# Attention layer with a routed expert layer on one core: expert blocks taken from three lists computed on chip, and the second norm moved to VectorE

## The chip, the cores and the metric

The kernel runs on 1 core of a Trainium2 chip. The metric is device time in microseconds (us). A core has TensorE (PE, with its weight loads PEld), VectorE (DVE), ScalarE (ACT), GpSimd (POOL) and SyncE (SP, which here only issues DMAs). Each runs its own instructions in program order and waits on semaphores.

## The reference, cut to what matters

```python
x = x + attention(layernorm(x))          # x: 4 batches x 1024 tokens x 128
# attention: q = x Wq, k = x Wk, v = x Wv; softmax(q k^T) * 1/sqrt(128), times v
scores = softmax(xn @ w_router + b_router)           # xn = layernorm(x), E = 8 experts
prob, expert = max(scores), argmax(scores)           # one expert for each token
h = relu(xn @ w1[expert] + b1[expert])               # 128 -> 256
x = x + (h @ w2[expert] + b2[expert]) * prob         # 256 -> 128
```

All data is float32.

## The kernel before, in words

The 4096 tokens are 8 groups of 512 (T = 4 tiles of 128). Step i of a pipeline works on four groups at once: logits and softmax of group g = i, the transposed probabilities and the mix with the values of p = i - 1, the output projection, second norm, router and scatter of r = i - 2, and the first norm of k = i + 2. Steps 2 to 5 are the body of a hardware loop, the others are written out. TensorE's order in a step is `transposes(c)` of the probabilities into the two banks `ps_t`, `mix(c)` into `ps_u`, `logits(j)` into `ps_s`, with `attend`, `queries`, `transpose_xn2`, `router` and `count` of other groups between them. The bank `ps_m` is shared in turn: `queries` writes it and VectorE reads it last (`q_lo_of`), and `transpose_xn2` waits for `q_lo` before it writes there. Step 8 holds only the last mix (p = 7), and step 9 the routing of the last group.

The second norm of group r: VectorE makes x1 (`residual`) and its mean and variance (`stats2_of`); GpSimd makes the scale and shift in four operations (`rsqrt`, L360 to L367), queued behind the scatters of group r - 1; ScalarE applies them (`norm2`, four activations, L734). TensorE transposes the result (L973) and multiplies it by the router (L979). VectorE picks the expert (`choose`, from L569), TensorE counts the tokens of each expert (`count`), and VectorE gives each token a row of the DRAM table `expert_rows` (`place_rows`, twenty small operations; `position`, L642, is the sixteenth). Blocks of 128 table rows are given out to experts as they fill, so that every block has one expert. There are 39 blocks. GpSimd scatters the rows of a group by four indirect DMAs (L432).

The expert phase walks the 39 blocks. SyncE waits until all scatters have landed and then loads the blocks in table order into a ring of 12, which lies in the memory of `probs`. TensorE waits for the third scatter of the last group, runs 56 dummy transposes (`keep_warm(WARM_TABLE)`, L895) and then for each turn a: transpose of block a (L1070), `up` of block a - 1 (L1077), `down` of block a - 2 (L1085), a register load of the block's expert. ScalarE copies the transposed block (L856) and applies relu (L862). VectorE copies the expert's w1 with its bias (`weights_of`, L709), adds b2 (L716) and combines with x1 (L719) for block a - 3, then loads the next expert number into a register (`TENSOR_LOAD`, L286). Transposed blocks, `up` and `down` have two PSUM banks each. GpSimd scatters each finished block to `out` by one indirect DMA (L459), each in its turn.

A dependence in this program is always a semaphore: an operation adds 1 (a DMA 16) and another engine waits for a count. An engine that waits holds back everything behind it.

## Time and profile before

| | us |
|---|---|
| median of 3 runs | 262.93 (261.85 to 263.9) |
| the profiled execution, its own time | 261.99 |
| its span in the trace | 260.3 |
| PE busy, of the span | 227.2 |
| DVE busy | 158.6 |
| ACT busy | 143.3 |
| POOL busy | 106.4 |

The span is what the trace covers; the time of the same execution is 1.7 us longer. PE's busy time is modelled, so a busy PE is not a PE at its peak. The page also cuts the span into 40 slices and gives for each the busy share of the engines and the clock that was granted to TensorE.

### The profile page before, as it was taken

The page shows a single profiled execution, that of the slowest core. Times are in us where ns is not written, and L with a number is a line of the kernel's source. Part 1 is how long each engine was busy: PE and PEld are TensorE (multiplying, and loading weights), DVE is VectorE, ACT ScalarE, POOL GpSimd, SP SyncE. Part 2 cuts the span into 40 slices and gives each one's busy share as a digit, 9 for nine tenths or more (in the row PEclk, how much of TensorE's full clock was granted, in tenths as well). Part 3 has the DMA queues.
Part 4 walks back from the last instruction along what each step waited for, and adds up shares of the span by engine and source line. Part 5 has one row for each costly group of instructions (what it writes and reads, how often), then busy time and mean ns, then how long its engine had stood idle before and what let it go on. Part 6 is the DMA issues. An engine that isn't in the chain of part 4 may idle for free.

```text
span 260.3 us, 5269 instructions
## 1 busy us (share of the span) xinstructions
PE 227.2 (87%) x1374; PEld 174.6 (67%) x1374; DVE 158.6 (61%) x590; ACT 143.3 (55%) x344; POOL 106.4 (41%) x183
## 2 busy tenths in 40 slices
PE   5989999999999999999999999971359999999910
PEld 5767666677676677676776776551358998998810
DVE  3587353768767859758658657336420678877720
ACT  2546565686685686586575565442101776676600
POOL 3850110411720730830801701704550477777770
PEclk9999999999999999999999999997559999999975
DMA  4999960001200211200211200200215555546200
GB/s 120 303 356 398 329 136 3 34 8 44 82 0 1 82 40 40 82 0 4 82 40 40 84 0 1 82 0 4 82 49 156 148 164 145 171 123 176 84 4 0
DMA packets 18759, 24.05 MB, mean 92 GB/s; under 512 B 4541, under 2 KB 14016, under 8 KB 18736
## 3 DMA queue, kind: packets, MB, share of 16 engines
q1 hardware_dynamic: 14672, 12.22, 16.9%
q0 software_dynamic: 4064, 11.56, 12.4%
q8 instruction: 10, 0.16, 0.3%
q14 instruction: 13, 0.11, 0.1%
HBM read 10.12 MB, written 12.01 MB: 85 GB/s over the span
## 4 chain that ended last, share of the span: by engine, by line
PE 70%; DVE 10%; issue 6%; POOL 5%; ACT 3%; DMA 1%; DVEq 1%; POOLq 1%; ACTq 0%
PE ps_u L949 18%; PE ps_s L924 17%; PE ps_t L936 9%; PE ps_s L1077 6%; PE ps_t L1085 4%; PE ps_s L895 3%; PE ps_m L979 3%; PE ps_m L961 2%; PE ps_m L887 2%; PE ps_m L973 2%; POOL expert_rows L432 2%; DVE probs L719 2%; POOL out L459 1%; DVE neg_max L528 1%; DVE probs L716 1%
## 5 line engine op out<-in xcount | busy, mean ns | idle before, releaser
L949 PE MATMUL ps_u<-probsT,values 128*128 128x512 f32 x128 | 65.6, 598 | 0.7 <-ACT probsT L781 0.7
L924 PE MATMUL ps_s<-keysT,qT 128*128 128x512 f32 (+1 forms) x192 | 54.3, 419 | 1.6 <-DVE keysT L503 1.0
L432 POOL DMA_INDIRECT expert_rows<-pay,position x32 | 32.2, 1007 | 49.0 <-DVE scan L649 40.4
L781 ACT COPY probsT<-ps_t 128x512 f32<-128x512 f32 x56 | 31.9, 584 | 31.3 <-PE ps_t L936 31.3
L772 ACT ACTIVATE probs<-ps_s,neg_max 128x1024 f32<-128x1024 f32 x32 | 35.8, 1117 | 20.9 <-DVE neg_max L528 10.5
L528 DVE TENSOR_REDUCE neg_max<-ps_s 128x1 f32<-128x1024 f32 x32 | 39.1, 1224 | 12.3 <-PE ps_s L924 11.5
L459 POOL DMA_INDIRECT out<-probs x39 | 38.0, 975 | 20.2 <-DVE probs L719 10.1
L924 PEld LDWEIGHTS ps_s<-keysT,qT 128*128 128x128 f32 x192 | 34.9, 188 | 13.8 <-issue 5.3
L936 PEld LDWEIGHTS ps_t<-ident,probs 128*128 128x128 f32 x256 | 30.7, 140 | 14.8 <-issue 8.1
L936 PE MATMUL ps_t<-ident,probs 128*128 128x128 f32 x256 | 37.2, 273 | 0.0
L862 ACT ACTIVATE probs<-ps_s,probs 128x128 f32<-128x128 f32 x78 | 24.4, 363 | 13.1 <-PE ps_s L1077 13.0
L709 DVE COPY probs<-w_sb 128x258 f32 x39 | 15.1, 388 | 20.5 <-DMA probs<-expert_rows 10.1
L1077 PE MATMUL ps_s<-probs 128*128 128x128 f32 x156 | 26.2, 291 | 0.8 <-ACT probs L856 0.4
L1085 PE MATMUL ps_t<-w_sb,probs 128*128 x156 | 24.3, 278 | 0.4 <-ACT probs L862 0.4
L1077 PEld LDWEIGHTS ps_s<-probs 128*128 128x128 f32 x156 | 20.4, 190 | 3.9 <-issue 2.8
L949 PEld LDWEIGHTS ps_u<-probsT,values 128*128 128x128 f32 x128 | 20.0, 191 | 3.0 <-issue 2.0
L895 PE MATMUL ps_s<-ident 128*128 128x128 f32 x106 | 15.7, 316 | 6.6 <-POOLq L437 5.0
L1085 PEld LDWEIGHTS ps_t<-w_sb,probs 128*128 128x128 f32 x156 | 20.5, 192 | 0.7 <-issue 0.5
L360 POOL TENSOR_SCALAR rstd<-mv 128x4 f32<-128x4 f32 x16 | 3.7, 233 | 42.0 <-DVE mv L479 41.1
L895 PEld LDWEIGHTS ps_s<-ident 128*128 128x128 f32 x106 | 14.7, 166 | 6.6 <-issue 5.0
L362 POOL TENSOR_TENSOR rstd<-rstd,minus_half 128x4 f32<-128x4 f32 x16 | 16.8, 1047 | 1.3
L734 ACT ACTIVATE pay<-pay,shift,rstd 128x128 f32<-128x128 f32 x32 | 13.2, 488 | 5.5 <-POOL shift L367 5.5
(109 smaller groups left out, 284.4 us busy)
## 6 DMA issues: line engine op xcount, KB each, us to landing
probs<-expert_rows SPq DMA_DIRECT2D x39, 130.0 KB, 2.3
expert_rows<-pad_rows POOLq DMA_DIRECT2D x1, 2600.0 KB, 20.1
expert_rows<-pad_rows POOLq DMA_DIRECT2D x1, 2470.0 KB, 12.1
values<-xn SPq DMA_DIRECT2D x8, 256.0 KB, 2.3
w_sb<-in_L_ffn_w SPq DMA_DIRECT2D x1, 1024.0 KB, 20.1
w_sb<-in_L_ffn_w SPq DMA_DIRECT2D x2, 512.0 KB, 20.4
out<-probs POOLq DMA_INDIRECT x39, 2.4
x_all<-in_L_attn_x SPq DMA_DIRECT2D x2, 256.0 KB, 3.1
```

What stands on the lines that cost most here:

```text
L432: pool.indirect_dma_start(out=table[:, :], out_offset=bass.IndirectOffsetOnAxis(ap=position[:, s, j:j + 1], axis=0), in_=pay[:, s, j, :], ...
L459: pool.indirect_dma_start(out=out_rows, in_=block_out[a % RING], in_offset=None, out_offset=bass.IndirectOffsetOnAxis(ap=block_in[a % RING ...
L528: dve.tensor_reduce(out=neg_max[:, s, j:j + 1], in_=ps_s[j % 2][:, :], axis=AX.X, op=ALU.max, negate=True).then_inc(max_ready, 1)
L772: act.activation(probs_tile(s, j), ps_s[j % 2][:, :], ACT.Exp, bias=neg_max[:, s, j:j + 1], accum_out=row_sum[:, s, j:j + 1]).then_inc(exp ...
L781: act.copy(probsT[:, c % 2, :], ps_t[c % 2][:, :]).then_inc(pT_copied[c % 2], 1)
L862: last = act.activation(hiddenT[a % 2][:, c * P:(c + 1) * P], ps_up(a)[:, c * P:(c + 1) * P], ACT.Relu, bias=block_w1[a % 2][:, H + c:H + ...
L895: pe.transpose(bank[:, 0:P], ident[:, :], ident[:, :])
L924: last = pe.matmul(ps_s[j % 2][:, h * G:(h + 1) * G], qT[:, s, qh, j * P:(j + 1) * P], keysT[:, kh, bass.ds(b * N + h * G, G)], start=(n = ...
L936: last = pe.transpose(ps_t[c % 2][:, j * P:(j + 1) * P], probs_tile(q, j)[:, c * P:(c + 1) * P], ident[:, :])
L949: pe.matmul(ps_u[:, :], values[:, c, :], probsT[:, c % 2, :], start=(c == 0), stop=(c == KC - 1)).then_inc(mixed, 1)
L1077: last = pe.matmul(ps_up(a)[:, c * P:(c + 1) * P], block_w1[a % 2][:, c * P:(c + 1) * P], block_T[a % 2], start=True, stop=True)
L1085: last = pe.matmul(ps_down(a), hiddenT[a % 2][:, c * P:(c + 1) * P], w2_sb[:, bass.ds(expert, 1), c, :].rearrange("p a d -> p (a d)"), sta ...
```

## The change

- Every engine's pipeline is written out, with no hardware loop.
- The second norm: VectorE adds epsilon to the variance (`var2`), GpSimd only raises it to the power -1/2, and VectorE applies it (`norm2`, four operations behind `row_max(g, 1)`).
- The block buffers have memory of their own, and the ring is 16 deep.
- The order of the blocks is computed on chip. A block is final when it is full, or when nothing more will come. Three lists hold 13, 8 and 18 blocks: the first after group 4, the second after group 6, the third after group 7. For each, VectorE computes which blocks are final and not yet taken (`note_open_blocks`, `order_blocks`), SyncE writes the list to DRAM and reads it back as one row, and loads each block at a register's address.
- The end is one written order. On TensorE the first block's transpose stands behind the last mix and the router of group 6, three more turns of the expert phase (`moe(1)` to `moe(3)`) stand among the routing of group 7, and `keep_warm(WARM_TABLE)` is gone.
- In the expert phase the transposed block and `down` have one PSUM region each, and VectorE finishes block a - 2 in turn a, where it finished block a - 3.
- GpSimd scatters the output of block 0 ahead of the scatters of group 7.

```diff
-    RING = 12
+    RING = 16
+    full = lambda r: -(-(G * (r + 1) - E * (P - 1)) // P)
+    STAGES = ((GROUPS - 4, full(GROUPS - 4)), (GROUPS - 2, full(GROUPS - 2) - full(GROUPS - 4)),
+              (GROUPS - 1, BLOCKS - full(GROUPS - 2)))
...
-        ps_in = lambda a: (ps_u, ps_m)[a % 2][:, 0:P]
-        ps_up = lambda a: ps_s[a % 2][:, 0:H]
-        ps_down = lambda a: ps_t[a % 2][:, 0:D]
+        ps_in = ps_s[0][:, 0:P]
+        ps_up = lambda a: (ps_s[0][:, G:G + H], ps_s[1][:, 0:H])[a % 2]
+        ps_down = ps_s[1][:, G:G + D]
...
+            for n, (r, count) in enumerate(STAGES):
+                lo, hi = FIRST[n], FIRST[n + 1]
+                sp.wait_ge(ordered, n + 1)
+                sp.dma_start(block_order[lo:hi, :], order_i[0:count, n:n + 1],
+                             allow_slow_non_contiguous=True).then_inc(order_out[n], 16)
+                sp.wait_ge(order_out[n], 16)
+                sp.dma_start(order_row[0:1, lo:hi], block_order[lo:hi, :].rearrange("n c -> c n"),
+                             allow_slow_non_contiguous=True).then_inc(order_in[n], 16)
+                sp.wait_ge(order_in[n], 16)
...
+                for a in range(lo, hi):
+                    which = nc.values_load_multi_w_load_instructions(
+                        order_row[0:1, a:a + 1], engines=[mybir.EngineType.SP], min_val=0, max_val=BLOCKS - 1,
...
+                    if a >= RING:
+                        sp.wait_ge(b_out[a % RING], 16 * (a // RING))
...
+                    sp.dma_start(block_in[a % RING], rows).then_inc(b_in[a % RING], 16)
...
-                rsqrt(mv2[:, :, :], rstd2[:, :], shift2[:, :], (scale2, 4 * r))
+                pool.tensor_tensor(rstd2[:, :], var2[:, :], minus_half[:, :], ALU.pow).then_inc(scale2, 1)
...
+            scale_x1(LAST - 1)
+            number_rows(LAST - 1)
+            scale_x1(LAST)
+            scatter_rows(LAST - 1)
+            scatter_outputs(0, 1)
+            number_rows(LAST)
+            scatter_rows(LAST)
+            scatter_outputs(1, BLOCKS)
...
+            def norm2(r):
+                s = r % 2
+                dve.wait_ge(scale2, r + 1)
+                for j in range(T):
+                    dve.tensor_scalar(pay[:, s, j, 0:D], pay[:, s, j, D:2 * D], mv2[:, j, 0:1], rstd2[:, j:j + 1],
+                                      ALU.subtract, ALU.mult).then_inc(xn2_ready, 1)
...
+                if n < len(STAGES) - 1:
+                    after_ordering()
+                    ordering_step(tt(at_end[:, :, :], block_end[:, :].unsqueeze(2).to_broadcast([P, BLOCKS, E]),
+                                     open_end[:, n, :].unsqueeze(1).to_broadcast([P, BLOCKS, E]), ALU.is_equal))
+                    after_ordering()
+                    ordering_step(dve.reduce_sum(is_open[:, :], at_end[:, :, :], axis=AX.X))
...
+                ordering_step(dve.tensor_tensor_scan(up_to[:, :], every[:, :], free[:, :], 0.0, ALU.mult, ALU.add))
...
+                if r == STAGES[0][0]:
+                    note_open_blocks(0)
+                    order_blocks(0)
...
+            choose(LAST - 1)
             dve.wait_ge(experts_in, 16 * (2 + 2 * HC))
...
+            moe(0)
+            residual(LAST)
+            stats2_of(LAST)
+            moe(1)
+            probability(LAST - 1)
+            place_rows(LAST - 1, 0)
+            norm2(LAST)
+            place_rows(LAST - 1, 1)
+            note_open_blocks(1)
+            moe(2)
+            choose(LAST)
+            probability(LAST)
+            moe(3)
+            place_rows(LAST, 0)
+            place_rows(LAST, 1)
+            order_blocks(1)
+            moe(4)
+            moe(5)
+            order_blocks(2)
+            for a in range(6, BLOCKS + 2):
+                moe(a)
...
+            mix(LAST, 5)
+            transpose_xn2(LAST - 1)
+            transposes(LAST, 7)
+            mix(LAST, 6)
+            mix(LAST, 7)
+            router(LAST - 1)
+            moe(0)
+            attend(LAST)
+            count(LAST - 1)
+            moe(1)
+            moe(2)
+            transpose_xn2(LAST)
+            moe(3)
+            router(LAST)
+            count(LAST)
+            for a in range(4, BLOCKS + 2):
+                moe(a)
```

How the written order moves work is seen at three places. First VectorE, between the last operations of `place_rows` for group 6 and `choose` for group 7, before (`pick` guards `choose`, `b_relu` and `b_down` the expert phase):

```order
L644 TENSOR_TENSOR moved<-over,delta 128x8
L645 SCALAR_TENSOR_TENSOR cap<-scan,need 128x8
L648 TENSOR_TENSOR nxt<-nxt,moved 128x8 [waits route]
L649 TENSOR_TENSOR scan<-scan 128x1
L655 TENSOR_REDUCE exp_sum<-exps 128x4 [waits exps_ready]
L657 RECIPROCAL pay<-exp_sum 128x4 [waits prob_ready]
L569 TENSOR_TENSOR logit<-ps_m,br_rep 128x32 [waits logit_psum]
```

and now:

```order
L659 TENSOR_TENSOR nxt<-nxt,moved 128x8 [waits route]
L660 TENSOR_TENSOR scan<-scan 128x1
L683 TENSOR_TENSOR open_end<-nxt,cap 128x8 [waits route]
L685 SCALAR_TENSOR_TENSOR open_end<-cap,open_end 128x8 [waits ordering]
L687 COPY allocated<-scan 128x1
L285 TENSOR_LOAD block_in2 [waits b_in2]
L727 ISA [waits b_relu]
L727 COPY block_w10<-w1_sb 128x258
L734 ISA [waits b_down]
L734 TENSOR_TENSOR block_y0<-ps_s1,b2_rep 128x128
L737 SCALAR_TENSOR_TENSOR block_out0<-block_y0,block_in0 128x128 [waits b_biased]
L579 TENSOR_TENSOR logit<-ps_m,br_rep 128x32 [waits logit_psum]
```

Between the two stand three small operations on the open blocks, the w1 copy of turn 2, and the finish of block 0, and the `exp_sum` pair has gone ahead.

Second TensorE, from the last scores of group 6 to the count of group 7, before (L973 is `transpose_xn2`, L979 `router`, L993 the first of `count`):

```order
L993 MATMUL ps_m<-chosen_b,before 128x8
L990 MATMUL ps_m<-chosen_b,ones 128x8 x4
L973 MATMUL ps_m<-ident,pay 128x128 [waits counts_ready,q_lo,x1_ready,xn2_ready]
L973 MATMUL ps_m<-ident,pay 128x128 x3
L979 MATMUL ps_m<-wr_sb,xn2T 128x8 [waits xn2T_ready]
L979 MATMUL ps_m<-wr_sb,xn2T 128x8 x3
L993 MATMUL ps_m<-chosen_b,before 128x8 [waits chosen_ready,pick]
```

and now (L1033 is `transpose_xn2`, L1063 to L1078 are turn 3 of the expert phase, L1039 is `router`):

```order
L1033 MATMUL ps_m<-ident,pay 128x128 [waits q_lo,counts_ready,x1_ready,xn2_ready]
L1033 MATMUL ps_m<-ident,pay 128x128 x3
L1063 MATMUL ps_s0<-ident,block_in3 128x128 [waits b_xT,b_in3]
L1070 MATMUL ps_s0<-block_T0,block_w10 128x128 [waits b_relu,b_w1,b_xT]
L1070 MATMUL ps_s0<-block_T0,block_w10 128x128
L1078 ISA [waits b_biased,b_relu]
L1078 MATMUL ps_s1<-w2_sb,hiddenT1 128x128
L1078 ISA
L1078 MATMUL ps_s1<-w2_sb,hiddenT1 128x128
L285 TENSOR_LOAD block_in3 [waits b_in3]
L1039 MATMUL ps_m<-wr_sb,xn2T 128x8 [waits xn2T_ready]
L1039 MATMUL ps_m<-wr_sb,xn2T 128x8 x3
```

The transpose of block 3, `up` of block 2 and `down` of block 1 now stand ahead of the last router.

Third VectorE in the steady part of the expert phase, two turns before:

```order
L286 TENSOR_LOAD probs [waits b_in4]
L709 ISA [waits b_relu]
L709 COPY probs<-w1_sb 128x258
L716 ISA [waits b_down]
L716 TENSOR_TENSOR probs<-ps_t1,b2_rep 128x128
L719 SCALAR_TENSOR_TENSOR probs<-probs 128x128 [waits b_biased]
L286 TENSOR_LOAD probs [waits b_in5]
L709 ISA [waits b_relu]
L709 COPY probs<-w1_sb 128x258
L716 ISA [waits b_down]
L716 TENSOR_TENSOR probs<-ps_t0,b2_rep 128x128
L719 SCALAR_TENSOR_TENSOR probs<-probs 128x128 [waits b_biased]
```

and now:

```order
L285 TENSOR_LOAD block_in11 [waits b_in11]
L727 ISA [waits b_relu]
L727 COPY block_w11<-w1_sb 128x258
L734 ISA [waits b_down]
L734 TENSOR_TENSOR block_y1<-ps_s1,b2_rep 128x128
L737 SCALAR_TENSOR_TENSOR block_out9<-block_y1,block_in9 128x128 [waits b_biased]
L285 TENSOR_LOAD block_in12 [waits b_in12]
L727 ISA [waits b_relu]
L727 COPY block_w10<-w1_sb 128x258
L734 ISA [waits b_down]
L734 TENSOR_TENSOR block_y0<-ps_s1,b2_rep 128x128
L737 SCALAR_TENSOR_TENSOR block_out10<-block_y0,block_in10 128x128 [waits b_biased]
```

The rows are the same; the addition of b2 now always reads `ps_s1`, where it read `ps_t0` and `ps_t1` in turn, and it is for the block whose `down` stands in the same turn of TensorE.

## Rows read from the trace of the kernel before

**Rows 1.** The page, part 1: busy time, share of the span, instructions

```profile
PE 227.2 (87%) x1374; PEld 174.6 (67%) x1374; DVE 158.6 (61%) x590; ACT 143.3 (55%) x344; POOL 106.4 (41%) x183
```

**Rows 2.** One line, the output scatters, and what GpSimd idled for before

```profile
L459 POOL DMA_INDIRECT out<-probs x39: 969/972/1072, 204.3 to 253.0; - x39
...
  DVE probs L719: 10.1, 6
```

**Rows 3.** Timeline (start us, us, engine, line, operation): GpSimd after the last mix

```profile
190.94 1.04 POOL L432 DMA_INDIRECT expert_rows<-pay,position  x1 [4.07 <-DVE scan L649]
...
204.27 0.97 POOL L459 DMA_INDIRECT out<-probs  x1 [8.47 <-DVE probs L719]
```

**Rows 4.** Timeline, step 5 around the second norm

```profile
109.14 1.04 POOL L362 TENSOR_TENSOR rstd<-rstd,minus_half 128x4 f32<-128x4 f32 x1
...
111.22 0.69 DVE L507 TENSOR_TENSOR qT<-ps_m,qT 128x512 fp32r<-128x512 f32 x1 [1.48 <-ACT qT L752]
...
112.77 0.14 PEld L973 LDWEIGHTS ps_m<-ident,pay 128*128 128x128 f32 x1 [0.37 <-ACT pay L734]
```

**Rows 5.** The existing norm on VectorE, one line

```profile
L497 DVE TENSOR_SCALAR xn<-x_all,rstd,shift x8: 340/342/347, 7.2 to 19.5; 128x128 f32<-128x128 f32 x8
```

**Rows 6.** Timeline, step 7: VectorE, ScalarE and TensorE

```profile
142.30 1.23 DVE L528 TENSOR_REDUCE neg_max<-ps_s 128x1 f32<-128x1024 f32 x1 [0.39 <-PE ps_s L924]
...
151.73 0.43 PEld L973 LDWEIGHTS ps_m<-ident,pay 128*128 128x128 f32 x4 [0.60 <-ACT pay L734]
```

**Rows 7.** Timeline, step 8 (last mix), TensorE

```profile
170.18 0.42 PEld L973 LDWEIGHTS ps_m<-ident,pay 128*128 128x128 f32 x4 [1.55 <-ACT pay L734]
```

**Rows 8.** Timeline, from the last mix to the last scatters

```profile
173.39 0.19 DVE L569 TENSOR_TENSOR logit<-ps_m,br_rep 128x32 f32<-128x32 f32 x1 [5.08 <-PE ps_m L979]
...
174.72 1.12 DVE L553 SCALAR_TENSOR_TENSOR pay<-ps_s,weight,x_all 128x128 f32<-128x128 f32 x4
...
176.66 0.41 DVE L479 BATCH_NORM_AGGREGATE mv<-stats 128x2 f32<-128x6 f32 x4
...
182.96 1.87 PE L979 MATMUL ps_m<-wr_sb,xn2T 128*128 128x8 f32 x8 [0.68 <-ACT xn2T L837]
...
184.87 0.19 DVE L569 TENSOR_TENSOR logit<-ps_m,br_rep 128x32 f32<-128x32 f32 x1 [4.37 <-PE ps_m L979]
...
187.10 0.17 DVE L611 TENSOR_TENSOR need<-counts,cap 128x8 f32<-128x8 f32 x1 [0.51 <-ACT counts L803]
...
189.75 0.17 DVE L642 CAST position<-place 128x4 int32<-128x4 f32 x1
```

**Rows 9.** 1 us stretches: PE, PEld, DVE, ACT, POOL busy, PEclk, DMA, GB/s

```profile
178.00:179.00 1.00, 0.00 (x0) 0.00 (x0) 0.83 (x6) 0.00 (x0) 0.92 (x2) 0.85 0.00 0
...
195.00:196.00 1.00, 1.00 (x8) 1.00 (x7) 0.00 (x0) 0.00 (x0) 0.81 (x1) 0.62 0.38 133
```

**Rows 10.** Timeline, expert blocks: VectorE and TensorE in step, and at the end

```profile
215.35 0.46 DVE L709 COPY probs<-w_sb 128x258 f32 x1 [0.23 <-issue]
...
215.89 0.52 PEld L1077 LDWEIGHTS ps_s<-probs 128*128 128x128 f32 x4 [0.19 <-issue]
...
216.05 0.35 DVE L719 SCALAR_TENSOR_TENSOR probs<-probs 128x128 f32<-128x128 f32 x1
...
216.33 0.53 PEld L1085 LDWEIGHTS ps_t<-w_sb,probs 128*128 128x128 f32 x4
...
216.60 0.49 DVE L709 COPY probs<-w_sb 128x258 f32 x1 [0.20 <-issue]
...
248.04 0.52 PEld L1085 LDWEIGHTS ps_t<-w_sb,probs 128*128 128x128 f32 x4 [0.54 <-issue]
...
248.90 0.29 DVE L716 TENSOR_TENSOR probs<-ps_t,b_rep 128x128 f32<-128x128 f32 x1 [0.39 <-PE ps_t L1085]
```

**Rows 11.** One line: copies of an expert's w1

```profile
L709 DVE COPY probs<-w_sb x39: 294/387/579, 200.3 to 246.0; 128x258 f32 x39
```

**Rows 12.** The page, part 6: KB each, median us from issue to landing

```profile
probs<-expert_rows SPq DMA_DIRECT2D x39, 130.0 KB, 2.3
```

More of the change, by code:

```diff
@@ new lines, in _, with step @@
+            stats1_of(2)
+            row_max(0, 0)
+            row_max(0, 1)
+            q_lo_of(1)
+            norm_rows(2)
+            row_max(0, 2)
+            row_max(0, 3)
+            xT_lo_of(2)
+            dve.wait_ge(router_in, 32)
+            dve.wait_ge(consts, CONSTS)
+            def step(i):
+                g, p, r, k, u = parts(i)
+                row_max(g, 0)
+                weights(p)
+                if r is not None:
+                    residual(r)
+                    stats2_of(r)
+                row_max(g, 1)
+                if r is not None:
+                    norm2(r)
@@ L696, in step @@
+                row_max(g, 2)
+                evacuate(p, 6)
+                if r is not None:
+                    choose(r)
+                row_max(g, 3)
+                if r is not None:
+                    probability(r)
+                    place_rows(r, 0)
                 if k is not None:
                     xT_lo_of(k)
-                if r is not None and not is_last_mix(g, p):
-                    place_rows(r, s, 1)
-            pipeline(dve, step)
-            dve.wait_ge(experts_in, 16 * (2 + 2 * HC))
@@ new lines, in _ @@
+            for i in range(1, GROUPS):
+                step(i)
+            weights(LAST)
+            residual(LAST - 1)
+            stats2_of(LAST - 1)
+            norm2(LAST - 1)
+            evacuate(LAST, 6)
+            choose(LAST - 1)
+            dve.wait_ge(experts_in, 16 * (2 + 2 * HC))
+            moe(0)
[6 more added lines that the diff above has]
+            place_rows(LAST - 1, 1)
@@ new lines, in transpose_xn2, with router @@
+            def transpose_xn2(r):
+                pe.wait_ge(xn2_ready, T * r + T)
+                pe.wait_ge(x1_ready, T * r + T)
+                pe.wait_ge(q_lo, min(r + 4, GROUPS))
+                if r == LAST:
+                    pe.wait_ge(counts_ready, r)
+                for j in range(T):
+                    last = pe.transpose(ps_m[:, j * P:(j + 1) * P], pay[:, r % 2, j, 0:D], ident[:, :])
+                last.then_inc(xn2T_psum, 1)
+            def router(r):
+                pe.wait_ge(xn2T_ready, r + 1)
+                for j in range(T):
+                    last = pe.matmul(ps_m[:, j * E:(j + 1) * E], xn2T[:, j * P:(j + 1) * P], wr_sb[:, :],
+                                     start=True, stop=True)
+                last.then_inc(logit_psum, 1)
@@ new lines, in count @@
+            def count(r):
+                pe.wait_ge(pick, PICK_STEPS * r + 1)
+                pe.wait_ge(chosen_ready, r + 1)
+                for j in range(T + 1):
+                    out_j = ps_m[:, j * E:(j + 1) * E]
+                    for i in range(min(j, T)):
+                        last = pe.matmul(out_j, ones[:, :], chosen_b[:, i, :], start=(i == 0),
+                                         stop=(j == T and i == T - 1))
+                    if j < T:
+                        last = pe.matmul(out_j, before[:, :], chosen_b[:, j, :], start=(j == 0), stop=True)
+                last.then_inc(counts_psum, 1)
@@ L1025, in step @@
+                mix(p, 0)
+                if r is not None:
+                    attend(r)
+                transposes(p, 2)
+                mix(p, 1)
+                logits(g, 1)
+                transposes(p, 3)
+                mix(p, 2)
+                transposes(p, 4)
+                mix(p, 3)
                 if u is not None:
```

1052 lines of the change are left out of this document (500 added, 552 removed).

## The prediction, made before the changed kernel was run

> **What bounds the kernel now.** I began with the busy shares: TensorE is busy 227 of 260 us [rows 1]. An average over stages with different limits doesn't say what the change is worth, so the next view was the line of the output scatters: 39 indirect DMAs of 0.97 us, begun between 204.3 and 253.0, so one each (253.0 - 204.3) / 38 = 1.28 us [rows 2]. GpSimd waits for a finished block hardly at all after the first: of 10.1 us of such waits one has 8.5 [rows 2, 3]. So in the expert phase GpSimd's queue is the limit, and the end is its last scatter: 253.0 + 0.97 = 254.0, then 6.3 us to the span's end at 260.3, which I keep. Between the last group's first table scatter at 190.94 and the first output at 204.27 [rows 3] GpSimd has four scatters of work (5.1 us) and 8.2 us of nothing. That gap, which is the way through the table, is what the lists can remove. They cannot shorten the 39 scatters.
>
> The yardstick for the new end is therefore: the start of the last group's table scatters, plus 4 of them, plus the outputs still to be scattered.
>
> **Attention steps 2 to 5.** TensorE sets the pace there. Before, it waited 0.37 us for the normed rows of x1 and began their transposes at 112.77 in step 5 [rows 4]. Now GpSimd makes one operation of four: the power of 1.04 us [rows 4] can start about 0.3 earlier than its 109.14, without the addition ahead of it, and ends near 109.9. VectorE, which has come to the new `norm2`, stands still for it, and then takes four operations of 0.34 us each, overlapped to 1.1 [rows 5]: 111.0. Behind it on VectorE come the statistics of the next first norm, 1.25 us (residual's end at 174.72 + 1.12 to the aggregate's end at 176.66 + 0.41 is the same work [rows 8]), and `q_lo`, 0.69 us, which ran at 111.22 after an idle 1.48 [rows 4]: it now ends near 113.0. The transposes wait for `q_lo`, since both use `ps_m`. They start 0.2 us later than now instead of 0.4 earlier. Bounds are a loss of 0.4 and a gain of 0.4 for each step; I take +0.2, four times: +0.8. Step 6 has no next first norm: its wait of about 0.4 goes. The written-out pipeline drops the loop's boundaries; I take -0.3, between 0 and -0.5. Sum before step 7: +0.1.
>
> A rule of the Trainium skill speaks against `norm2` on VectorE. The page "SBUF — State Buffer", in its section "Who interferes with whom", says that VectorE's fast two-port operations and GpSimd lock one pair of ports against each other, and that the loser waits for the whole instruction; it names indirect DMA issue as a loser. The trace agrees on one side only: the w1 copies stretch from 0.29 to 0.58 us [rows 11] beside scatters that stay within 0.97 to 1.07 [rows 2]. By the rule a `norm2` that meets a scatter could cost its length again; by the rows it meets none, as it waits for GpSimd's power, which is queued behind the scatters.
>
> **Step 7, the first list.** `order_blocks(0)` stands on VectorE at the end of step 6. Dependent small operations cost 0.22 us each (12 between 187.10 and 189.75 [rows 8]). There are about 11 such, 2.4 us, and two over 312 elements. Their price lies between the 0.35 of 128 elements [rows 10] and the 1.23 of 1024 [rows 6]; by a line through both 0.5 each. Sum 3.4 us, against 0.39 of idle before the next `row_max` [rows 6]: VectorE is 3.0 late. ScalarE's first exponential waits for that maximum, and `evacuate(2)` is queued behind it. TensorE needs that copy at mix(2). Bounds for its stall are 0, if two logits and a transpose cover it, and all 3.0; I take the middle, 1.5, since TensorE has about that much other work in front of mix(2). Against this the wait of 0.60 for the normed rows [rows 6] goes. Net +0.9, so step 8 begins 1.0 late.
>
> **Step 8.** Before, TensorE waited 1.55 us for the normed rows of group 6 [rows 7], behind ScalarE and four GpSimd operations, themselves behind the last scatters of group 5. Now three small GpSimd operations are gone, about 1 us, and VectorE's 1.1 for four tiles replaces ScalarE's, so nearly all of the 1.55 could go; but VectorE's copy of chunk 6 is queued behind `norm2`, and mix(6) needs it. I take 1.0 as given back, which cancels the lateness. `choose(6)`, at 173.39 before [rows 8], stays where it was (bounds -1.0 and +1.0).
>
> **Routing of the last group.** Here the change puts expert work in front of the last routing. VectorE's own queue from `choose(6)` to `choose(7)`: choose 1.4, w1 copy with register load 0.6, residual and statistics 2.4 (174.72 to 177.07 [rows 8]) and the added epsilon 0.2, a copy 0.6, probability 0.4, `place_rows` 3.3 (fifteen steps of 0.22), `norm2` 1.1, open blocks 0.5, a copy 0.6: 11.1 us without a gap, to 184.5. Only then can TensorE run `up(2)`, which now stands before the last router. TensorE's clock matters here: before, it fell to 1.2 GHz at 178.8 (granted 0.85 in the stretch 178 to 179 [rows 9]), while TensorE stood idle, and rose near 195.6 [rows 9], under the 56 dummy transposes. Little work stands in the same window now, so I assume the low clock: `up` and `down`, 0.52 each at 2.4 GHz [rows 10], take 2.1, and the router 1.87 as now [rows 8]. `choose(7)` begins at 188.5, not 184.87: +3.6. Behind it VectorE does the copy of turn 3 and finishes block 1 (1.3 us) before `place_rows(7)`; before, it waited 0.8 for the counts there. The table scatters start at 190.94 + 3.6 + 0.7 = 195.3. If the clock stayed at 2.4 GHz, 2.0 us less.
>
> **End by GpSimd.** 195.3 + (4 + 38) x 1.28 = 249.0. Before: 254.0.
>
> **End by TensorE and VectorE.** After `place_rows(7)` VectorE computes list 1 (2.8 us), runs turns 4 and 5, then list 2 (1.2): turn 6's copy starts near 202.5, with three outputs ready for GpSimd, which arrives at 200.4. Then the pace. `down` has one PSUM region and VectorE finishes block a - 2 in turn a, so one loop ties two blocks: w1 copy to `up` 0.54 (215.35 to 215.89), `up` to `down` 0.44 (to 216.33), `down` to the b2 addition 0.86 (248.04 to 248.90), to the combination 0.31, combination to the next copy 0.55 (216.05 to 216.60) [all rows 10]: 2.70 us. With the median copy of 0.39 [rows 11] for the 0.46 of that row 2.63, or 1.32 a block. Bounds: 1.27 with copies at 0.29, 1.50 with copies at 0.58 and 0.4 for the register load instead of 0.23. I take 1.32, since the median is over the same mix with scatters. 202.5 + 32 x 1.32 = 244.7 for the last copy, 3.7 more to its output and 1.0 for the scatter: 249.4. This is a hair behind GpSimd, so the end is 249.4, 4.6 earlier than 254.0.
>
> **The queue of SyncE.** Each list costs two small DMAs in a row. The nearest row has 2.3 us from issue to landing [rows 12], so 4.6, and 2.3 for the block. List 2 is also queued behind the loads of blocks 16 to 20, which wait for the outputs 0 to 4 to land: the last is issued by 200.4 + 4 x 1.28 = 205.5 and lands near 208 with the same latency. Block 21 then lands near 215 and is wanted at 202.5 + 15 x 1.32 = 222. The cover is 7 us; I cost the lists on SyncE at nothing.
>
> **Sum.** The profiled execution has 261.99 with span 260.3; 4.6 less is 257.4. It lies 0.9 below the median of 262.93, so the forecast is 262.93 - 4.6 = 258.3.
>
> **Rivals.** (1) TensorE keeps 2.4 GHz through the routing, the expert work between having filled its idle time, or VectorE's detour is shorter: scatters start at 193.3 or earlier and GpSimd alone sets the end, 247. For it: four turns of matmuls where there were none. Against: they come as single turns with 2 us and more between them. Time 255.5. (2) The pace of the loop becomes the bound: it decides from about 1.46 us a block, where nothing is gained; at its upper bound of 1.50, with copies blocked by scatters and the low clock lasting two blocks longer, the last copy is at 252.5 and the end at 257 to 258, 3.5 later than before: 266.5. For it: copies of 0.46 and 0.49 in [rows 10]; against: the median. At 1.41 to 1.45 the time is within 1% of now. (3) A list comes too late and TensorE starves: the change doesn't do what it says. It takes 7 us beyond the sum of the queue's times before it costs anything, and 4 more would give 262.
>
> **Numbers.** Forecast 0.52, rival 1 0.16, pace within 1% 0.14, rival 2 beyond it 0.12, rival 3 0.06. A difference under 1% is about what can't be told from none; 1% is 260.3 and 265.6. Faster 0.68, same 0.19, slower 0.13. The forecast's own range is 256 to 260.5 (clock 2.0, steps 1.0 either way); to hold 8 in 10 it reaches from 254.5 to 264.
>
> **What would show it.** Right: `choose(7)` 3 to 4 us later after the last mix than now; no wait for a block's load; output scatters 1.28 to 1.34 apart, without the 8.5 us hole; in step 7 a wait of TensorE near mix(2). Wrong: outputs spaced 1.4 and more, TensorE at 1.2 GHz in the expert phase, waits on `b_in`, or a second norm that TensorE waits for in steps 2 to 5.

## The result, and the profile after

Over 17 runs of each kernel on one chip the changed kernel took 260.97 us in the median (258.77 to 261.92), the kernel before 263.58 (261.85 to 264.49). The ratio is 0.9908, with a 95% interval of 0.9883 to 0.9932: 2.4 us faster, where 4.6 had been forecast. A second batch gave 0.9894 (0.9853 to 0.9934). The profiled execution of the changed kernel took 260.54 us with a span of 258.8, that of the kernel before 261.99 with 260.3.

First the page of the changed kernel, part 1, and the line of its output scatters, which answer to [rows 1, 2]:

```profile
PE 230.8 (89%) x1318; PEld 174.1 (67%) x1318; DVE 174.2 (67%) x664; ACT 132.4 (51%) x312; POOL 102.2 (39%) x166
```

```profile
L456 POOL DMA_INDIRECT out<-block_out,block_in x39: 967/973/1062, 190.3 to 251.6; - x39
...
  DVE block_out L737: 12.7, 31
```

TensorE is no less busy than before. GpSimd, which before had one large hole and five short waits, 1.6 us together, now waits 31 times for VectorE's `block_out`, 12.7 us together. Its timeline (start, duration, engine, line, operation) shows where, and answers to [rows 3]:

```profile
195.73 1.04 POOL L447 DMA_INDIRECT expert_rows<-pay,position  x1 [3.96 <-DVE scan L660]
...
200.92 0.97 POOL L456 DMA_INDIRECT out<-block_out,block_in  x1 [0.30 <-issue]
...
209.84 0.97 POOL L456 DMA_INDIRECT out<-block_out,block_in  x1 [0.30 <-DVE block_out L737]
211.21 0.98 POOL L456 DMA_INDIRECT out<-block_out,block_in  x1 [0.41 <-DVE block_out L737]
212.60 0.97 POOL L456 DMA_INDIRECT out<-block_out,block_in  x1 [0.41 <-DVE block_out L737]
```

The hole of 8.5 us is gone: the fourth table scatter begins at 199.64 and the first of the remaining outputs at 200.92. But from 209.84 on the outputs are 1.39 apart, with a wait each, and the last begins at 251.57. From 211.21 that is (251.57 - 211.21) / 29 = 1.392. Before, it was 1.28. One block of the expert phase on TensorE and VectorE, and the same at the end of the run, where no w1 copy, no `up` and no transpose are left (timeline; PEld is the weight load that opens a `down`):

```profile
207.97 0.52 PEld L1078 LDWEIGHTS ps_s<-w_sb,hiddenT 128*128 128x128 f32 x4
...
208.83 0.29 DVE L734 TENSOR_TENSOR block_y<-ps_s,b_rep 128x128 f32<-128x128 f32 x1 [0.29 <-PE ps_s L1078]
...
209.16 0.35 DVE L737 SCALAR_TENSOR_TENSOR block_out<-block_y,block_in 128x128 f32<-128x128 f32 x1
209.36 0.56 PEld L1078 LDWEIGHTS ps_s<-w_sb,hiddenT 128*128 128x128 f32 x4 [0.15 <-issue]
```

```profile
248.36 0.52 PEld L1078 LDWEIGHTS ps_s<-w_sb,hiddenT 128*128 128x128 f32 x4 [0.24 <-issue]
...
249.22 0.29 DVE L734 TENSOR_TENSOR block_y<-ps_s,b_rep 128x128 f32<-128x128 f32 x1 [0.71 <-PE ps_s L1078]
...
249.75 0.52 PEld L1078 LDWEIGHTS ps_s<-w_sb,hiddenT 128*128 128x128 f32 x4 [0.87 <-issue]
```

`down` at 207.97, the b2 addition on its result 0.86 later, 0.29 of addition, and the next `down` 0.24 after its end: 1.39. At the end again 249.75 - 248.36 = 1.39, and now a wait of 0.87 stands in the row, with nothing else to do. So a loop seems to tie each block to the next through the only PSUM region of `down`; experiments 1 to 6 test it.

The steps before that, in the order of the prediction. Step 5, answering to [rows 4, 5], then the first list in step 7 with the waits of ScalarE and TensorE (at mix(2)) behind it, answering to [rows 6]:

```profile
109.77 1.08 POOL L385 TENSOR_TENSOR rstd<-var,minus_half 128x4 f32<-128x4 f32 x1
...
110.88 1.12 DVE L570 TENSOR_SCALAR pay<-pay,mv,rstd 128x128 f32<-128x128 f32 x4 [0.96 <-POOL rstd L385]
...
114.03 0.14 PEld L1033 LDWEIGHTS ps_m<-ident,pay 128*128 128x128 f32 x1 [0.24 <-issue]
```

```profile
143.69 0.48 DVE L693 TENSOR_TENSOR at_end<-block_end,open_end 128x312 f32<-128x312 f32 x1
...
146.48 1.23 DVE L525 TENSOR_REDUCE neg_max<-ps_s 128x1 f32<-128x1024 f32 x1
...
147.74 1.11 ACT L849 ACTIVATE probs<-ps_s,neg_max 128x1024 f32<-128x1024 f32 x1 [4.92 <-DVE neg_max L525]
...
149.47 1.12 PE L1011 MATMUL ps_u<-probsT,values 128*128 128x512 f32 x2 [1.07 <-ACT probsT L857]
```

Step 8, answering to [rows 7], and the routing of the last group, answering to [rows 8]:

```profile
169.95 1.12 DVE L570 TENSOR_SCALAR pay<-pay,mv,rstd 128x128 f32<-128x128 f32 x4 [2.78 <-POOL rstd L385]
...
171.12 0.42 PEld L1033 LDWEIGHTS ps_m<-ident,pay 128*128 128x128 f32 x4 [0.89 <-DVE pay L570]
...
174.89 0.19 DVE L579 TENSOR_TENSOR logit<-ps_m,br_rep 128x32 f32<-128x32 f32 x1 [3.23 <-PE ps_m L1039]
```

```profile
180.30 0.68 PE L1070 MATMUL ps_s<-block_T,block_w 128*128 128x128 f32 x4 [2.26 <-DVE block_w L727]
...
189.13 0.19 DVE L579 TENSOR_TENSOR logit<-ps_m,br_rep 128x32 f32<-128x32 f32 x1 [3.10 <-PE ps_m L1039]
...
194.59 0.17 DVE L653 CAST position<-place 128x4 int32<-128x4 f32 x1
```

The granted clock, answering to [rows 9] (stretches of 1 us; PEclk is the third number from the end):

```profile
181.00:182.00 1.00, 0.58 (x4) 0.29 (x3) 0.86 (x6) 0.63 (x2) 0.00 (x0) 0.57 0.00 0
...
201.00:202.00 1.00, 1.00 (x8) 1.00 (x7) 0.90 (x5) 0.41 (x2) 0.89 (x1) 0.69 0.37 133
```

Worked out from the mixed stretches, TensorE ran at 1.2 GHz (0.50) from 178.7 to 195.8 before and from 181.1 to 201.6 now, and at 2.4 GHz on either side, until the last blocks were through.

**Two traces do not start alike.** Near 6 us both kernels run 18 dummy transposes on TensorE. They took 2.13 us in the profiled execution of the kernel before and 4.05 in that of the changed kernel, the pace of 2.4 and of 1.2 GHz: the 56 such transposes of the kernel before start 0.21 us apart while 0.50 is granted (to 195.8) and 0.11 apart after it.

```profile
6.09 2.13 PE L895 MATMUL ps_s<-ident 128*128 128x128 f32 x18
```

```profile
6.22 4.05 PE L981 MATMUL ps_s<-ident 128*128 128x128 f32 x18
```

It is no effect of the change. In the fourteen traces of the changed kernel and its variants that follow below they took 2.13 us six times and 3.47 to 4.05 eight times, and 3.53 in a variant of the kernel before. I call 2.13 the short start and 4.05 the long one; five traces lie between, at 3.47 to 3.65. Whatever follows is shifted: `choose(0)` began at 55.95 to 56.20 after the short start and at 57.85 to 58.06 after the long one. Below, times of different traces are therefore compared as distances, from `choose(6)` on above all.

### The profile page after: what moved, and what is told of

Read it like the earlier page. It is cut to its first block, busy times and chain, and to the rows that moved or that the text cites. A ratio compares the mean times of both kernels' runs of the same rounds, so it can differ in the third digit from the quotient of the medians.

```text
span 258.8 us, 4844 instructions
## 1 busy us (share of the span) xinstructions
PE 230.8 (89%) x1318; PEld 174.1 (67%) x1318; DVE 174.2 (67%) x664; ACT 132.4 (51%) x312; POOL 102.2 (39%) x166
## 4 chain that ended last, share of the span: by engine, by line
PE 75%; DVE 10%; issue 6%; POOL 2%; ACT 2%; DMA 1%; SPq 1%; POOLq 0%; DVEq 0%; ACTq 0%
PE ps_u L1011 18%; PE ps_s L991 16%; PE ps_s L1078 9%; PE ps_t L1000 9%; PE ps_s L1070 8%; PE ps_s L1063 3%; PE ps_m L1039 3%; PE ps_m L973 2%; DVE neg_max L525 2%; PE ps_m L1021 2%; PE ps_m L1033 2%; PE ps_s L981 1%; POOL expert_rows L447 1%; PE ps_m L966 1%; DMA wv_sb<-in_L_attn_Wv 1%
## 5 line engine op out<-in xcount | busy, mean ns | idle before, releaser
L991 PE MATMUL ps_s<-keysT,qT 128*128 128x512 f32 x192 | 54.2, 419 | 1.2 <-DVE keysT L516 0.6
L456 POOL DMA_INDIRECT out<-block_out,block_in x39 | 38.0, 975 | 15.2 <-DVE block_out L737 12.7
L1070 PE MATMUL ps_s<-block_T,block_w 128*128 128x128 f32 x156 | 28.2, 307 | 9.8 <-issue 4.8
L894 ACT ACTIVATE hiddenT<-ps_s,block_w 128x128 f32<-128x128 f32 x78 | 24.4, 364 | 22.1 <-PE ps_s L1070 22.1
L1070 PEld LDWEIGHTS ps_s<-block_T,block_w 128*128 128x128 f32 x156 | 22.0, 204 | 11.6 <-issue 8.6
L1078 PE MATMUL ps_s<-w_sb,hiddenT 128*128 x156 | 28.6, 309 | 0.7 <-DVE block_y L734 0.7
L1078 PEld LDWEIGHTS ps_s<-w_sb,hiddenT 128*128 128x128 f32 x156 | 21.9, 202 | 5.3 <-issue 3.9
L734 DVE TENSOR_TENSOR block_y<-ps_s,b_rep 128x128 f32<-128x128 f32 x39 | 11.3, 291 | 11.9 <-PE ps_s L1078 11.5
L727 DVE COPY block_w<-w_sb 128x258 f32 x39 | 11.9, 305 | 6.0 <-issue 2.4
L737 DVE SCALAR_TENSOR_TENSOR block_out<-block_y,block_in 128x128 f32<-128x128 f32 x39 | 13.7, 352 | 1.4
```

Of the source, the lines that this page charges most:

```text
L456: pool.indirect_dma_start(out=out_rows, in_=block_out[a % RING], in_offset=None, out_offset=bass.IndirectOffsetOnAxis(ap=block_in[a % RING ...
L737: dve.scalar_tensor_tensor(block_out[o % RING], block_y[o % 2], rows[:, C_PROB:C_PROB + 1], rows[:, D:2 * D], ALU.mult, ALU.add).then_inc( ...
L894: last = act.activation(hiddenT[h % 2][:, c * P:(c + 1) * P], ps_up(h)[:, c * P:(c + 1) * P], ACT.Relu, bias=block_w1[h % 2][:, H + c:H + ...
L991: last = pe.matmul(ps_s[j % 2][:, h * G:(h + 1) * G], qT[:, g % 2, qh, j * P:(j + 1) * P], keysT[:, kh, at:at + G], start=(n == 0), stop=( ...
L1070: last = pe.matmul(ps_up(h)[:, c * P:(c + 1) * P], block_w1[h % 2][:, c * P:(c + 1) * P], block_T[h % 2], start=True, stop=True)
L1078: last = pe.matmul(ps_down, hiddenT[d % 2][:, c * P:(c + 1) * P], w2_sb[:, bass.ds(expert_at[d], 1), c, :].rearrange("p a d -> p (a d)"), ...
```

## The experiments

The changed kernel is called C. All ratios are to the kernel before, with 95% intervals. 

**1. Two regions for `down`.**

```diff
-ps_down = ps_s[1][:, G:G + D]
+ps_down = lambda a: (ps_s[1][:, G:G + D], ps_t[1][:, 0:D])[a % 2]
-    wait(pe, b_biased, d)
+    wait(pe, b_biased, d - 1)
```

> The changed kernel, but `down` alternates between two PSUM regions (block d waits for the b2 addition of block d - 2, no longer of d - 1). Theory A, the single region is a loop of one block (down to addition 0.86, addition 0.29, back to the next down 0.24: 1.39): the outputs come 1.28 to 1.33 apart instead of 1.39, the end is that of GpSimd's queue or of the loop over two blocks, 2.0 to 3.5 us earlier; ratio to the kernel before 0.977 to 0.984. Rival B, the pace is set by the two-block loop through the w1 copy, or by register loads and handoffs: still 1.37 to 1.40 apart, ratio 0.989 to 0.992.

Measured: 257.14 us, ratio 0.9763 (0.9726 to 0.9800), 3.8 us faster than C by the medians, a little more than the 2.0 to 3.5 expected. GpSimd's line and timeline:

```profile
L456 POOL DMA_INDIRECT out<-block_out,block_in x39: 971/972/992, 188.3 to 247.4; - x39
...
  issue: 10.4, 34
  DVE block_out L737: 2.4, 4
```

```profile
209.09 0.97 POOL L456 DMA_INDIRECT out<-block_out,block_in  x1 [0.30 <-issue]
...
247.38 0.97 POOL L456 DMA_INDIRECT out<-block_out,block_in  x1 [0.30 <-issue]
```

(247.38 - 209.09) / 30 = 1.276, and the waits for `block_out` fell from 31 to 4. Theory A holds and B falls.

**2. The same, and block a - 3 finished in turn a** from turn 7 on, on VectorE (`o = a - 3`).

> As the run with two regions, and from turn 7 on VectorE finishes block a - 3 in turn a, as the kernel before did, so that the loop w1 copy, up, down, addition, copy ties three blocks instead of two. If that loop of about 2.65 us was the next bound (1.32 a block), this is 0.5 to 1.5 us faster than the run with two regions alone and outputs are 1.28 apart; if GpSimd's queue already was the bound there, the two agree within 0.3 us and the ratio is 0.976 to 0.980.

Measured: 257.10 us, 0.9758 (0.9720 to 0.9796), equal to experiment 1. With two regions GpSimd's queue was already the bound.

**3. The same question from the other side: one region in the kernel before.**

```diff
-ps_down = lambda a: ps_t[a % 2][:, 0:D]
+ps_down = lambda a: ps_t[0][:, 0:D]
-    wait(pe, b_biased, a - 1)
+    wait(pe, b_biased, a)
```

> The kernel before with one PSUM region for `down` instead of two (block a waits for the b2 addition of block a - 1), nothing else. Theory A, the loop down, addition, next down takes 1.39 us a block wherever there is one region: outputs 1.39 apart instead of 1.28, 38 x 0.115 = 4.4 us later, ratio 1.014 to 1.018. Rival, the 1.39 comes from something else of the changed kernel (block loads through registers, single region for the transposed block, finishing block a - 2 in turn a): spacing stays 1.28, ratio 0.998 to 1.002.

Measured: 272.73 us, ratio 1.0379 (1.0332 to 1.0426), more than expected. At the end, where no copies are left, the loop of 1.39 shows as in C (timeline of `down`):

```profile
260.07 0.52 PEld L1085 LDWEIGHTS ps_t<-w_sb,probs 128*128 128x128 f32 x4 [0.21 <-issue]
...
261.46 0.52 PEld L1085 LDWEIGHTS ps_t<-w_sb,probs 128*128 128x128 f32 x4 [0.87 <-issue]
```

Over the whole phase the outputs are (263.28 - 206.77) / 37 = 1.53 apart. From 237 to 258 they mostly alternate between 1.39 and about 1.65, and VectorE's copy of w1 stands waiting for ScalarE's relu there:

```profile
244.18 0.30 DVE L709 COPY probs<-w_sb 128x258 f32 x1 [0.78 <-ACT probs L862]
...
245.54 0.30 DVE L709 COPY probs<-w_sb 128x258 f32 x1 [0.48 <-ACT probs L862]
```

The one-region loop is confirmed in the other kernel, but it accounts for 4.4 of the 9.4 us only. The other 5 were not foreseen. I put them down to finishing block a - 3: the addition that frees the region then stands on VectorE behind a copy that waits for a later block's relu. That is argued from the order and these rows; no run has one region and a - 2 in the kernel before.

**4 to 6. Fifteen outputs left out.** The outputs of the odd blocks from 9 on are not scattered (15; the expectation miscounts them), so GpSimd is no bound and the loops show bare: in C, with two regions, and with two regions and a - 3. SyncE takes such a block's buffer again once the block is done. Each ran once, so only the spacing within a trace is used.

```diff
 pool.wait_ge(b_done, a + 1)
+if a >= 8 and a % 2: continue
```

> The changed kernel, but the outputs of the odd blocks from 9 on are not scattered at all (16 of 39 left out, so the output lacks them). GpSimd is then far from being a bound, and the spacing of the blocks on VectorE shows the loop of TensorE and VectorE alone. Theory A, loop of one block through the single region: 1.39 us a block as with all scatters. Rival B, half or more of the 0.11 above 1.28 is interference by GpSimd or the handoff to it: 1.33 or less.

> The same 16 outputs left out, with two regions for down. Shows the next bound below 1.28: if it is the loop over two blocks through the w1 copy as I summed it in the prediction (1.27 with copies of 0.29), the copies come 1.22 to 1.28 apart; if VectorE's own queue (copy 0.30, addition 0.29, combination 0.35 and the register load), 1.05 to 1.20.

> The same with block a - 3 finished in turn a from turn 7 on. If the loop over two blocks was the bound with two regions, the spacing falls here by 0.05 or more, to VectorE's queue at 1.05 to 1.20; if it was VectorE's queue already, the two agree within 0.02.

Timelines of VectorE's w1 copies, an early and a late one of the three kernels in that order:

```profile
205.42 0.32 DVE L736 COPY block_w<-w_sb 128x258 f32 x1 [0.18 <-issue]
...
247.15 0.36 DVE L736 COPY block_w<-w_sb 128x258 f32 x1
```

```profile
206.56 0.30 DVE L736 COPY block_w<-w_sb 128x258 f32 x1
...
243.38 0.30 DVE L736 COPY block_w<-w_sb 128x258 f32 x1
```

```profile
208.44 0.30 DVE L736 COPY block_w<-w_sb 128x258 f32 x1 [0.63 <-ACT hiddenT L903]
...
239.92 0.29 DVE L736 COPY block_w<-w_sb 128x258 f32 x1 [0.19 <-ACT hiddenT L903]
```

The distances are 41.73 / 30 = 1.391, 36.82 / 29 = 1.270, and 31.48 / 28 = 1.124. So the spacing of C is its own and owes nothing to GpSimd's queue; the loop over two blocks is real and 1.27 long, as the prediction had summed it with copies of 0.29. What bounds the third kernel at 1.124 is not settled. Its number lies in the range expected for VectorE's queue, but VectorE was idle for 6.5 of the 30.9 us from 209.0 to 239.9, 2.8 of them in front of copies waiting for the relu (two such waits stand in the rows above), while the profile shows no idle time of TensorE in that stretch.

**7. The last router ahead of turn 3.** On TensorE, ScalarE and VectorE `moe(3)` moves behind `count(LAST)`, `counts_of(LAST)` and `place_rows(LAST, 1)`.

```diff
 transpose_xn2(LAST)
-moe(3)
 router(LAST)
 count(LAST)
+moe(3)
```

> The changed kernel with one region, but turn 3 of the expert work stands behind the last group's router, counts and place_rows on TensorE, ScalarE and VectorE, not before them. Theory: the detour costs what the prediction put on it, so the last group's table scatters start 2 to 3.5 us earlier (from 195.7 to 192.2 to 193.7) and, as VectorE's whole queue moves along, the end too: ratio 0.978 to 0.984. Rival: the outputs are bound by the pace from turn 4 on, which needs the list and its blocks anyway, and the end moves by less than 1 us: ratio 0.987 to 0.991.

> Both edits, two regions for down and the last router ahead of turn 3. If GpSimd's queue is then the bound, the end is the start of the last table scatters (192.2 to 193.7) plus 42 x 1.275: 245.8 to 247.3 against 252.5 in the changed kernel, ratio 0.964 to 0.972. If the two gains do not add, since something else is late by then, it is 0.975 or more.

Measured: 258.37 us, 0.9815 (0.9778 to 0.9851), and with two regions 254.38, 0.9652 (0.9619 to 0.9685). `choose(7)` came 11.79 us after `choose(6)` in both, not 14.24; the gains add.

**8. The low clock.** Dummy transposes into a free PSUM bank in TensorE's waits, first on the kernel with both edits of experiment 7, later on C itself.

```diff
     pe.transpose(ps_in, block_in[a % RING][:, 0:D], ident[:, :]).then_inc(b_x_psum, 1)
+keep_warm({2: 16, 4: 14, 5: 14}.get(a, 0), ps_u)
```

> The kernel with two regions and the router ahead of turn 3, with 66 dummy transposes in TensorE's waits between 177 and 197 (16, 6, 5, 11, 14, 14 at six places, each group shorter than the wait it stands in at 2.4 GHz). If the granted clock then stays at 1.00, transposes of xn2, router, counts and expert matmuls of that stretch take half: the last table scatters start 1.2 to 1.8 us earlier and the end with them, ratio 0.958 to 0.961. Rival: the clock falls all the same, and the dummy transposes at half speed stand in the way of the router: ratio 0.965 to 0.970.

> The changed kernel (one region, turn 3 ahead of the last router) with 77 dummy transposes in TensorE's waits (16 and 36 ahead of up(1) and up(4), 8 ahead of up(2), 6 and 11 ahead of the xn2 transposes and the last counts). The prediction priced the low clock at 2.0 us on the way to the last router and asked no more of it. If the clock stays at 1.00 and that price holds, choose(7) comes 12.2 us after choose(6) instead of 14.2, the last table scatters start 2.0 us earlier, and with the turns at 198 to 202 at full clock too the end is 2.0 to 3.5 us earlier: ratio 0.978 to 0.984. Rival, VectorE's own queue sets choose(7) (w1 copy of turn 2 and 3 behind place_rows): 0.3 to 1.0 us, ratio 0.986 to 0.990.

Measured: 252.96 us, 0.9619 (0.9582 to 0.9655), against 254.38 without; and C with 77 of them 257.46, 0.9779 (0.9749 to 0.9810), 3.0 us below the 260.45 of C beside it. (Its own counts are 16, 6, 8, 11 and 36.) In the first the granted clock stayed at 1.00 from 176 to 243, in the second it was low only from 197.0 to 200.4, and the 36 in front of up(4) had come to an end at 194.7. In C `choose(7)` came 12.60 after `choose(6)`, not 14.24, so the low clock costs 1.6 us up to there.

The first run missed its expectation on one point: the last table scatters were to start 1.2 to 1.8 us earlier, and they start 17.94 us after `choose(6)`, against 17.88 without the dummy transposes, though `choose(7)` came 0.74 earlier (11.05). Without them GpSimd waited for VectorE's `scan` there; with them it is GpSimd that comes late, behind the scatters of group 6 and of output 0, and no engine is named for its wait (without, then with them):

```profile
191.99 1.04 POOL L447 DMA_INDIRECT expert_rows<-pay,position  x1 [1.02 <-DVE scan L660]
```

```profile
188.33 0.97 POOL L456 DMA_INDIRECT out<-block_out,block_in  x1 [0.31 <-issue]
...
190.86 1.21 POOL L447 DMA_INDIRECT expert_rows<-pay,position  x1 [0.93 <-issue]
```

What is gained comes behind it: from there to the last output 52.77 us instead of 53.38.

**9. The first list at the end of step 7**, with both edits of experiment 7:

```diff
     note_open_blocks(0)
-    order_blocks(0)
...
+order_blocks(0)
 weights(LAST)
```

> The kernel with two regions and the router ahead of turn 3, with the first list worked out at the end of step 7 instead of at the end of step 6. Theory: TensorE's stall of about 1.3 us at mix(2) of step 7 goes, step 8 starts 1.0 to 1.3 us earlier, ratio 0.960 to 0.962. Rival: VectorE then comes 1.7 us later to the residual of step 8, so that group 6's normed rows are what TensorE waits for, and the first block loads land as they are wanted: gain under 0.4, ratio 0.963 to 0.967.

Measured: 254.72 us, 0.9681 (0.9653 to 0.9710), no gain, and above both ranges. Up to `choose(6)` it did what was expected: 171.76, against 172.92 in the first run of experiment 8, which had the same short start. The time was lost afterwards: TensorE stayed at 1.2 GHz until 202.6, and GpSimd's outputs came 1.9 to 2.4 us apart between 197.4 and 203.7. With the dummy transposes the gain stays:

> Two regions for down, the last router ahead of turn 3, the 66 dummy transposes, and the first list at the end of step 7. The late list gained 1.15 us up to the last mix in its own run and lost it again while TensorE's clock stayed low for longer; with the dummy transposes the clock should stay at 1.00 throughout and the gain remain: every scatter of GpSimd 1.0 to 1.2 us earlier than with the dummy transposes alone, ratio 0.956 to 0.959. Rival: the blocks of list 0 land too late for turns 0 to 2 and the gain goes there: ratio 0.961 to 0.964.

Measured: 251.70 us, 0.9575 (0.9532 to 0.9618), 11.2 us below the kernel before by the ratio. It is the fastest of all.

**10. The second norm back on ScalarE and GpSimd**, with both edits of experiment 7; in a second run with ScalarE's copy of chunk 5 ahead of it.

```diff
-norm2(r)            # VectorE, one pow on GpSimd
+norm2(r)            # ScalarE, four operations on GpSimd
```

> The kernel with two regions and the router ahead of turn 3, with the second norm as in the kernel before: four small operations of GpSimd, then four tiles on ScalarE. It undoes one part of the change alone. By the prediction's steps (norm2 on VectorE costs 0.2 in each of steps 2 to 5, saves 0.4 in step 6 and 1.0 in step 8, and about 1.0 on the way to the last router) this is 1 to 2 us slower than with norm2 on VectorE: ratio 0.969 to 0.973. Rival, the part is worth nothing or costs VectorE's queue more than it saves: ratio 0.961 to 0.966.

> Two regions, router ahead of turn 3, second norm on ScalarE and GpSimd as before, and in step 8 ScalarE's copy of chunk 5 ahead of the norm, as in the kernel before. By the prediction's step (1.0 us given back in step 8) choose(6) comes 1.0 us later after choose(5) than with the norm on VectorE, 18.8 instead of 17.8 us, and about 1.0 more on the way to the last router: ratio 0.971 to 0.975. Rival, the 4.6 us of the earlier run were the norm's own: ratio 0.985 or more. Rival, step 8 gains nothing from VectorE: 0.964 to 0.968.

Measured: 260.32 us, 0.9891 (0.9865 to 0.9917), slower than either expectation, and 257.25, 0.9766 (0.9735 to 0.9796). Up to step 7 the place of the norm makes no difference: with equal starts `choose(1)` to `choose(5)` began at 77.75, 97.61, 117.33, 137.19, 157.29 with the norm on ScalarE and at 77.76, 97.64, 117.32, 137.19, 157.28 in experiment 2 with it on VectorE. In step 8 the first run had the copy of chunk 5 queued behind the norm, which itself waited for GpSimd, and TensorE stood 3.04 us at mix(5); that wait is of my order, not of the norm. In the second run that wait is gone, and TensorE waits for the norm in step 8 and again for the last group (first run, then second):

```profile
173.41 0.30 PEld L1018 LDWEIGHTS ps_u<-probsT,values 128*128 128x128 f32 x2 [3.28 <-ACT probsT L852]
173.41 1.13 PE L1018 MATMUL ps_u<-probsT,values 128*128 128x512 f32 x2 [3.04 <-ACT probsT L852]
```

```profile
172.82 0.66 PE L1039 MATMUL ps_m<-ident,pay 128*128 128x128 f32 x4 [1.71 <-ACT pay L864]
...
185.06 1.11 PE L1039 MATMUL ps_m<-ident,pay 128*128 128x128 f32 x4 [1.22 <-ACT pay L864]
```

`choose(6)` then comes 19.41 after `choose(5)`, against 17.79 with the norm on VectorE, and `choose(7)` 12.17 against 11.79 after that: 2.0 us for the part in the traces, 2.9 in the medians.

**11. C once more.**

> The changed kernel itself once more, as the control of this batch: ratio 0.988 to 0.993. If its profile starts fast (the 18 dummy transposes near 6 us in 2.1 us instead of 4.0), the low clock should last beyond 203 and the last output scatter start 0.5 to 2.0 us before the 251.57 of the first profile.

Measured: 260.45 us, 0.9894 (0.9853 to 0.9934). This profile has the short start, and yet its last output begins at 251.27, only 0.30 before that of the profile with the long one:

```profile
201.00:202.00 1.00, 0.43 (x2) 0.46 (x3) 0.84 (x3) 0.25 (x1) 0.70 (x2) 0.50 0.56 137
...
206.00:207.00 1.00, 1.00 (x8) 0.96 (x8) 0.65 (x2) 0.47 (x3) 0.36 (x1) 0.82 0.67 205
```

```profile
202.93 0.97 POOL L456 DMA_INDIRECT out<-block_out,block_in  x1 [0.30 <-issue]
...
204.72 0.98 POOL L456 DMA_INDIRECT out<-block_out,block_in  x1 [0.82 <-DVE block_out L737]
...
206.64 0.98 POOL L456 DMA_INDIRECT out<-block_out,block_in  x1 [0.94 <-DVE block_out L737]
```

The low clock lasts to 206.4 in it, and the outputs come 1.8 and 1.9 apart meanwhile. Nearly all of the 2 us of the start are given back there.

## Why the prediction was wrong, step by step

**The pace of the expert phase ("End by TensorE and VectorE") is the step that failed.** The text said that `down` has one PSUM region, and then summed only the loop over two blocks through the w1 copy, 2.63 us or 1.32 a block. The loop over one block, which the single region makes, was not summed. Two of its three parts stood in [rows 10]: 0.86 from `down` to the addition (248.04 to 248.90) and 0.29 of addition. The third, from the addition's end to the next `down`, had no row and was to be bounded; it measured 0.24. Together 1.39. Experiments 1 to 6 show it: a second region gives 3.8 us and a spacing of 1.276, one region gives the kernel before the same 1.39 at its end, and the 1.39 stands with fifteen outputs less on GpSimd. The other loop was sized rightly at its lower end (1.27): the copies' median in C was 0.298 (L727), not 0.387. That 1.39 lies within the bounds of 1.27 to 1.50 is luck: they were bounds of that other loop, for slow copies, and the copies were fast. That the median lies within the range of 254.5 to 264 doesn't speak for the loop that was summed either.

**The account.** The forecast was made against a trace with the short start, so it is set against the profile of experiment 11, whose last scatter ends at 251.27 + 0.97 = 252.24 where 249.4 was forecast. Turn 6's copy began there at 201.12, not 202.5: -1.4. From it to the last copy at 246.93 the 32 turns took 45.81 us, 1.43 each instead of 1.32: +3.6. Of this 2.2 is the loop at full clock (32 x 0.07); the remaining 1.3 to 1.4 fall on the low clock, which lasts over turns 6 to 9 in this trace (copies at 201.12, 202.39, 204.56, 206.49). From the last copy to the end 5.3 instead of 4.7: +0.6. Sum +2.8. The forecast missed the median by 2.7, of which 0.65 lies in the anchor: the median of the kernel before was 262.93 in the runs shown and 263.58 in the seventeen.

**Steps 2 to 6**: forecast +0.2 in each of steps 2 to 5, -0.4 in step 6 and -0.3 for the loops, +0.1 in sum. From `choose(0)` to `choose(4)` the kernel before took 79.58 us and C 79.11; experiment 10 gives the norm's place no share in it. TensorE waited for no norm there, and 0.24 before the transposes of step 5, less than the 0.37 of before. The value taken, +0.2, was too high within its bounds of -0.4 and +0.4. On the rule weighed there (the Trainium skill, "SBUF — State Buffer", section "Who interferes with whom"): the section names as the loser the descriptor generation of GpSimd's DMAs, which the prediction read as the issue of these indirect ones. The 32 operations of `norm2` took 0.336 to 0.347 us each, none stretched. But none of them ran beside an indirect scatter, as the prediction had reasoned, so no run here tests the rule on them.

**Step 7, the first list**: VectorE 3.0 late was forecast; `row_max(7, 0)` began 9.43 us after `choose(4)` instead of 6.54, 2.9 late. From `choose(4)` to `choose(5)` C took 20.08 against 18.77: +1.3 where +0.9 net was forecast; with the list moved (experiment 9) it is 18.78. TensorE's wait at mix(2) was foreseen and is there: 1.07 in its row, and mix(2) starts 12.42 us after `choose(4)` instead of 11.20.

**Step 8**: 1.0 given back was forecast; 17.76 against 18.86 is 1.1. Experiment 10 puts 1.6 on the norm, so about 0.5 of it is lost again in this step; where was not shown.

**Routing**: from `choose(6)` to `choose(7)` 14.24 against 11.48, +2.8 where +3.6 was forecast; the 189.13 looks like the forecast 188.5 only because of the long start. The low clock was foreseen and priced at 2.0, and measured 1.6 up to `choose(7)` (experiment 8); that it would last into the expert turns stood only in rival 2, as two blocks, and not in the forecast. The detour of turn 3 measured 2.45 (experiment 7). From `choose(7)` to the first table scatter 6.60 against 6.07: +0.5, forecast +0.7. (The wait for the counts that the prediction puts at 0.8 is 0.51 in [rows 8]; its own terms, 1.3 less 0.8, would give 0.5. And rival 1's 247 would be 255.9 in time, not 255.5.)

**The queue of SyncE** cost nothing, as forecast: no row has TensorE waiting for a block's load.

What stays open: in the two profiles of C, with the long and the short start, the last output scatter ends 194.6 and 196.2 us after `choose(0)`, in the kernel before 197.8. So C is 3.2 or 1.6 us shorter, and the 2.6 between the medians lies between; how often each kind of run comes was not counted.

## What to carry to other kernels

Sum every loop that a buffer closes, the shortest too: from its writer to its reader and back to the writer, divided by the number of buffers, and take the largest as the pace. One PSUM region between two engines made 1.39 us a block where the queue that used to bound the phase needs 1.28, and a second one, four edited lines, gave back more than the whole change had. And where a change takes dummy work out of a wait, read the granted clock of the work behind that wait too.
